# Query and key columns by dimension, and stacking loads of 8 KB runs in two halves

### Which function is being tuned?

```python
def _L0_attn_a_ref(hidden_states, Wq, bq, Wk, bk, Wv, bv, Wo, bo):
    nh, hd = (16, 16)
    def proj(W, bias):
        y = hidden_states @ W.T + bias
        return y.reshape(b, s, nh, hd).transpose(0, 2, 1, 3)
    q, k, v = proj(Wq, bq), proj(Wk, bk), proj(Wv, bv)
    scores = jnp.einsum('bhqd,bhkd->bhqk', q, k) / scale
    scores = jnp.where(causal[None, None], -jnp.inf, scores)
    attn = jax.nn.softmax(scores, axis=-1)
    out = jnp.einsum('bhqk,bhkd->bhqd', attn, v)
    ...
    return out @ Wo.T + bo
x = x + _L0_attn_a_ref(_layernorm(x, axis=-1), ...)
x = x + _L0_ffn_ref(_layernorm(x, axis=-1), ...)
x = x + _L0_attn_b_ref(_layernorm(x, axis=-1), ...)
x = x + _L0_ffn_ref(_layernorm(x, axis=-1), ...)
```

### What was edited?

The host's weights are unchanged. At the start GpSimd copies the columns of Wq and Wk so that, within each half of 8 heads, columns go by dimension and then head (the bias is loaded in that order). A dimension's 8 heads then lie next to each other in the scratch, 8 KB in one run. The stacked rows are ordered in three groups: query parts 0, 1, 2 against key part 0 (48 rows), query parts 0, 1 against key part 1 (32 rows), query part 0 against key part 2 (16 rows); the key part is broadcast. Each half of the heads is loaded by six DMAs with a semaphore of its own; a half's loads wait for the scores of that half, and the maxima wait for one half before unit 0 and for the other before unit 22.

```diff
-PAIRS = ((0, 0), (0, 1), (1, 0), (1, 1), (0, 2), (2, 0))
-KROWS = len(PAIRS) * HD
+QRUNS, KRUNS = ((0, 3), (0, 2), (0, 1)), (0, 1, 2)
+KROWS = sum(n for _, n in QRUNS) * HD
...
-        NW = 7
+        NW = 5
...
+        HALF_UNITS = (0, len(units) // 2)
...
+        def stack_count(b, par):
+            return 16 * len(QRUNS) * (b - par + 2)
...
-            for i, w in enumerate(("Wq", "Wk", "Wv", "Wo")):
-                sp.dma_start(wqkvo[:, i], d[w].rearrange("(c p) n -> p c n", p=P)).then_inc(w_in, 16)
-            sp.dma_start(qkbias[:, :], d["bqk"]).then_inc(w_in, 16)
+            for i, w in enumerate(("Wq", "Wk")):
+                sp.dma_start(qk32[:, i, :], d[w].rearrange("(c p) n -> p c n", p=P)).then_inc(qk_in, 16)
+            for i, w in enumerate(("Wv", "Wo")):
+                sp.dma_start(wqkvo[:, 2 + i], d[w].rearrange("(c p) n -> p c n", p=P)).then_inc(w_in, 16)
+            sp.dma_start(qkbias[:, :], d["bqk"].rearrange("(g e) j -> e g j", e=HD)).then_inc(w_in, 16)
...
             def store_parts(b, par):
-                split, read = b + 1, 16 * 12 * (b - 1)
+                split, read = b + 1, stack_count(b - 2, par)
                 sp.compute_val(read)
                 sp.wait_ge(qk_part3, split)
                 if not isinstance(b, int) or b >= 2:
-                    sp.wait_ge(stacked, read)
+                    sp.wait_ge(stacked[par][0], read)
+                    sp.wait_ge(stacked[par][1], read)
                 sp.dma_start(scr[par].rearrange("s j p t -> p s j t"), parts[:, :, :, :]).then_inc(parts_out, 16)
 
             def stack(b, par):
-                written, used = 16 * (b + 1), NH * (b - 1)
-                sp.compute_val(used)
+                written = 16 * (b + 1)
+                sp.compute_val(written)
                 sp.wait_ge(parts_out, written)
-                if not isinstance(b, int) or b >= 2:
-                    sp.wait_ge(pv_done, used)
-                for n, (kp, qp) in enumerate(PAIRS):
-                    r = slice(HD * n, HD * n + HD)
-                    sp.dma_start(QS[par][r], scr[par, qp, 0:2].rearrange("m (g e) t -> e (m g) t", e=HD)).then_inc(stacked, 16)
-                    sp.dma_start(KS[par][r], scr[par, kp, 2:4].rearrange("m (g e) t -> e (m g) t", e=HD)).then_inc(stacked, 16)
+                for m in range(2):
+                    if not isinstance(b, int) or b >= 2:
+                        sp.wait_ge(sc_psum, 3 * (NH * (b - 2) + 8 * (m + 1)))
+                    heads = slice(8 * m, 8 * m + 8)
+                    r = 0
+                    for (first, n), part in zip(QRUNS, KRUNS):
+                        q = scr[par, first:first + n, m].rearrange("s (e g) t -> s e (g t)", e=HD)
+                        k = scr[par, part:part + 1, 2 + m].rearrange("s (e g) t -> s e (g t)", e=HD)
+                        sp.dma_start(QS[par][r:r + n * HD, heads].rearrange("r g t -> r (g t)"), q).then_inc(stacked[par][m], 16)
+                        sp.dma_start(KS[par][r:r + n * HD, heads].rearrange("r g t -> r (g t)"),
+                                     k.to_broadcast([n, HD, 8 * S])).then_inc(stacked[par][m], 16)
+                        r += n * HD
...
+            pool.wait_ge(qk_in, 32)
+            for i in range(2):
+                for c in range(HC):
+                    nc.gpsimd.tensor_copy(wqkvo[:, i, c, :].rearrange("p (m e g) -> p m e g", m=HC, e=HD),
+                                          qk32[:, i, c * H:(c + 1) * H].rearrange("p (m g e) -> p m e g", m=HC, e=HD)).then_inc(by_dim, 1)
...
             def maxima(b, par):
-                pe.wait_ge(stacked, 16 * 12 * (b + 1))
                 for u in range(len(units)):
+                    if u in HALF_UNITS:
+                        pe.wait_ge(stacked[par][HALF_UNITS.index(u)], stack_count(b, par))
                     unit(b, par, u)
                 turn_maxima(b)
...
             def attend(b, par, nxt, more):
                 pe.wait_ge(m_stacked, 16 * SPLITS * (b + 1))
                 for h in range(NH):
-                    if nxt and h == FIRST_SLOT:
-                        pe.wait_ge(stacked, 16 * 12 * (b + 2))
                     todo = list(unit_range(h)) if nxt else []
 
                     def ahead(n):
 
                         for u in todo[:n]:
+                            if u in HALF_UNITS:
+                                pe.wait_ge(stacked[1 - par][HALF_UNITS.index(u)], stack_count(b + 1, 1 - par))
                             unit(b + 1, 1 - par, u)
                         del todo[:n]
...
             pe.wait_ge(w_in, 16 * NW)
+            pe.wait_ge(by_dim, 2 * HC)
```

More of the change, by code:

```diff
@@ L139, in build_attention @@
         w_in = sem("w_in")
+        qk_in = sem("qk_in")
+        by_dim = sem("by_dim")
         ones_set = sem("ones_set")
@@ L153, in build_attention @@
         parts_out = sem("parts_out")
-        stacked = sem("stacked")
+        stacked = [[sem(f"stacked{i}{m}") for m in range(2)] for i in range(2)]
         v_psum = sem("v_psum")
```

### What did one profiled run look like?

One profiled execution on the slowest core, in us unless ns is written; L12 is line 12 of the kernel. 1 busy time (PEld: TensorE's weight loads), 2 busy tenths in 40 slices (PEclk: granted clock), 3 DMA queues, 4 the chain that ended last, 5 costly groups with the idle time before them and its releaser, 6 DMA issues. The chain is left out here.

```text
span 2724.5 us, 29506 instructions
## 1 busy us (share of the span) xinstructions
PE 2024.2 (74%) x8480; PEld 1100.0 (40%) x8481; DVE 1327.5 (49%) x2188; ACT 852.7 (31%) x1617; POOL 640.2 (23%) x657
## 2 busy tenths in 40 slices
PE   3586775876877399999837578777776459999960
PEld 1244443433444166666512223333332236666630
DVE  4554453454442111111128999999999521111123
ACT  1142332432433122222242455534543112222210
POOL 0001011011011111111157243244343211111136
PEclk9598987988988699999967788887897679999985
DMA  5905415326320531111123000000000061111115
GB/s 142 104 1 86 64 23 87 54 33 86 56 32 16 171 105 46 44 44 46 37 52 87 0 10 6 16 16 16 0 16 16 31 228 44 46 45 45 45 58 152
DMA packets 98558, 150.36 MB, mean 55 GB/s; under 512 B 14464, under 2 KB 72640, under 8 KB 98368
## 3 DMA queue, kind: packets, MB, share of 16 engines
q1 hardware_dynamic: 72352, 77.85, 15.4%
q0 software_dynamic: 26112, 71.34, 8.3%
HBM read 93.17 MB, written 55.57 MB: 55 GB/s over the span
## 5 line engine op out<-in xcount | busy, mean ns | idle before, releaser
L1741 PE MATMUL ma_yp<-ma_hC,cf 128*128 128x512 f32 x512 | 328.8, 776 | 176.8 <-DVE ma_hC L1626 176.0
L1140 DVE TENSOR_TENSOR f_hid<-f_gate,f_up_p 128x512 f32<-128x512 f32 x144 | 99.1, 688 | 520.1 <-PE f_up_p L1185 520.1
L1616 DVE TENSOR_TENSOR_SCAN ma_hs<-ma_dA,ma_dBx 128x1024 f32<-128x1024 f32 x128 | 306.9, 2398 | 28.0 <-ACT ma_dA L1552 28.0
L419 DVE TENSOR_REDUCE rowmax<-mx 128x1 f32<-128x384 f32 (+3 forms) x352 | 212.1, 639 | 221.6 <-PE mx L563 217.3
L350 ACT ACTIVATE probs<-sc 128x384 f32<-128x384 f32 (+1 forms) x384 | 184.2, 528 | 308.6 <-PE sc L593 306.9
L1180 PE MATMUL f_gate_p<-f_w,f_exT 128*128 x576 | 275.1, 600 | 2.1 <-ACT f_exT L1114 1.3
L1203 PE MATMUL f_out_p<-f_w,f_hT 128*128 x1152 | 272.7, 380 | 1.5 <-ACT f_hT L1122 1.5
L1185 PE MATMUL f_up_p<-f_w,f_exT 128*128 x576 | 272.3, 595 | 0.0
L1741 PEld LDWEIGHTS ma_yp<-ma_hC,cf 128*128 128x128 f32 x512 | 109.5, 232 | 329.0 <-DVE ma_hC L1626 233.2
L1203 PEld LDWEIGHTS f_out_p<-f_w,f_hT 128*128 128x128 f32 x1152 | 207.8, 190 | 25.2 <-issue 2.9
L1100 POOL DMA_DIRECT2D expert_rows_out<-f_yo x136 | 74.4, 547 | 553.9 <-DVE f_yo L1135 540.7
(11 more groups left out here) (200 smaller groups left out, 2684.8 us busy)
## 6 DMA issues: line engine op xcount, KB each, us to landing
f_w<-in_w_dram SPq DMA_DIRECT2D x48, 512.0 KB, 4.8
f_xin<-expert_rows_in POOLq DMA_DIRECT2D x144, 128.0 KB, 2.3
expert_rows_out<-f_yo POOLq DMA_DIRECT2D x144, 128.0 KB, 2.0
qk_parts<-parts SPq DMA_DIRECT2D x8, 1536.0 KB, 6.1
QS<-qk_parts SPq DMA_DIRECT2D x48, 256.0 KB, 14.6
KS<-qk_parts SPq DMA_DIRECT2D x48, 256.0 KB, 16.9
out_dram<-x SPq DMA_DIRECT2D x16, 256.0 KB, 2.3
x<-in_hidden_dram SPq DMA_DIRECT2D x1, 3072.0 KB, 15.1
```

Source lines behind the costliest of these rows:

```text
L419: nc.vector.tensor_reduce(rowmax[:, i, h:h + n], mx[u % 2][:, 0:n * (i + 1) * P].rearrange("p (h k) -> p h k", h=n), AX.X, ALU.max).then_i ...
L1616: nc.vector.tensor_tensor_scan(hs[n % 2][:, :, :].rearrange(flat), dA[n % AHEAD][:, :, :].rearrange(flat), dBx[n % 2][:, :, :].rearrange(f ...
L1741: last = nc.tensor.matmul(yp[:, c, :], ident, hC[n % 2][:, c, :], start=n == 0, stop=n == NS - 1)
```

### How long did it take before?

| | |
|---|---|
| median of 3 runs | 2729.44 us (2726.53 to 2732.67) |
| the profiled execution | 2726.05 us |
| its span | 2724.5 us |
| TensorE busy, matmul | 2024.2 us, 74% |
| VectorE busy | 1327.5 us, 49% |
| ScalarE busy | 852.7 us, 31% |
| GpSimd busy | 640.2 us, 23% |
| mean granted TensorE clock | 0.862 |

### What was predicted before the run?

TensorE's waits for the stacking loads were taken as the bound, then VectorE's slot placing; 6 x 11 + 12 + 15 = 93 us of gain led to a forecast of 2637 us, between 2618 and 2665.

### Faster or slower?

The edit hardly moved the run time (+0.49%).

| | before | after |
|---|---|---|
| median of 5 runs | 2729.31 us | 2742.74 us (2737.96 to 2744.01) |
| ratio, 95% interval | | 1.0049 [1.0038, 1.0061] |
| span of the profiled execution | 2724.5 us | 2741.2 us |
| TensorE busy, matmul | 2024.2 us | 2024.2 us |
| first scores of batch 0 start | 132.96 us | 165.03 us |

The kernel became half a per cent slower. The last two rows say where: batch 0's scores start 32 us later, the eight batches behind them take 13 us less (797.5 us before, 784.3 after), and the rest of the program follows 19 us late.

What follows compares the result with a forecast made beforehand.

Steps and rivals of the forecast that it cites:

- half 0 land 15.7 us after its issue: Stacking loads: at the old rate half 0 takes 15.7 us, landing near 331, before TensorE wants it at 334.5.
- longer runs should only help: Stacking loads: the longer runs can only improve on the old rate of 3 MB in 31.5 us.
- The slower way that the prediction named: Stacking loads: too few DMA engines, half the rate, half 1 some 17 us late seven times, about 2850 us; slower 0.04.
- the prediction's sum: Attention stage gain: 6 x 11 + 12 for the first batch pair + 15 of the 16.7 = 93 us.
- seven waits of 12 us: TensorE waiting for stacked rows before the next batch's maxima: 12.57 us, seven times, 60.5 + 24.6 = 85.1 us.
- VectorE, placing the router's slots, would end last: Attention stage: VectorE finishes slots at about 337.6, maxima now begin at 348.64, so some 11 us of each 12 come out.
- The few us of clock: TensorE: shorter idle stretches may also spare it some low clock, a few us.
- The copies on GpSimd: Kernel start: four copies beside VectorE's memsets, before the first projection, cost nearly nothing.

### Why was the prediction wrong?

**The main cause.** Five sixths of the stacked rows (48 and 32 of 96) are now loaded by two or three of the 16 DMA engines, so that half the bytes take nearly as long as all of them did (29.5 us against 31.6), and what stands behind these loads comes late: the kernel took 2742.74 us instead of 2729.31. The outermost count of those loads is the number of parts, 3 or 2, and while they ran the busy share of the 16 engines was 0.19, what three engines give, at 70 GB/s, where the kernel before kept all 16 busy at 109 GB/s. With the 16 dimensions put outermost and nothing else changed, all 16 were busy at 161 GB/s and the kernel took 2657.27 us instead of 2742.74. With outermost counts of 8 and 4 the share was 0.49 and 0.25, and the time 2659.33 and 2684.07 us. The Trainium skill, "DMA: Bandwidth & Descriptors", section "Why a DMA increments its semaphore by 16 and not by 1", says that a load uses the largest number of engines up to 16 that divides the slowest dimension of both its sides that isn't of size 1. By that rule 3 parts into 48 rows give 3 engines and 2 parts into 32 rows give 2, and the shares above agree.

**The step that failed.** The prediction let half 0 land 15.7 us after its issue, at the old rate, and said that longer runs should only help. It landed after 29.5 us, since the rate fell with the number of engines. The diff showed it: the source began with `s`, the parts, and the broadcast with `n`. Both sides' outermost dimension had to be read before a rate was carried over from loads that began with 16 dimensions.

**Where the time went.** With half 0 alone taking nearly as long as both halves had, TensorE's wait for the stacked rows shrank only from about 12 to 8 or 9 us in most batches and grew to 13.85 and 2.63 in the last; in sum it did not shrink at all, 77.2 us before and 78.2 after. The loss came from elsewhere: three small loads with the rows of batch 0's maxima stood in SyncE's queue and on the DMA engines behind batch 1's loads, and TensorE waited 36.2 us for them where it had waited 7.83. With these three issued ahead of batch 1's loads they cost 7.78 us, 16.15 us came back as a wait for batch 1's rows at head 5 of batch 0, and the kernel took 2733.35 us. The prediction never looked at what else is in that queue.

**The slower way that the prediction named**, loads on too few DMA engines at half the old rate, was the right mechanism and nearly the right rate for half 0 (29.5 us for half the bytes), but it was priced at 2850 us and given 4 chances in 100. The price was too high because it let half 1 land 31 us behind half 0 and charged 17 us for it in seven batches. It landed within 21 us of half 0 in batch 0 (90.23 and 110.70), and TensorE waited for it in two batches, 4.16 and 2.63 us.

**A term counted twice.** Even with the 16 dimensions outermost and the loads on 16 engines the gain was 72.6 us by the medians (2729.87 to 2657.27) and not the 93 of the prediction's sum. The sum took seven waits of 12 us, from 60.5 us on TensorE's matmuls and 24.6 us on its weight loads. These are the same waits seen from the engine's two sides: the timeline of the kernel before has five, and the weight loads' 24.6 us are the last two of them, 11.83 and 12.79 us.

```profile
244.20 0.60 PE L591 MATMUL sc<-QS,KS 99*128 99x512 bf16 x1 [12.02 <-DMA KS<-qk_parts]
...
441.57 1.94 PE L988 MATMUL misc<-cf,f_xh 128*128 128x128 f32 x8 [17.48 <-DVE f_xh L840]
...
557.20 0.60 PE L591 MATMUL sc<-QS,KS 99*128 99x512 bf16 x1 [11.46 <-DMA KS<-qk_parts]
658.92 0.10 PEld L591 LDWEIGHTS sc<-QS,KS 99*128 99x128 bf16 x1 [11.83 <-DMA KS<-qk_parts]
658.93 0.61 PE L591 MATMUL sc<-QS,KS 99*128 99x512 bf16 x1 [11.72 <-DMA KS<-qk_parts]
760.31 0.11 PEld L591 LDWEIGHTS sc<-QS,KS 99*128 99x128 bf16 x1 [12.79 <-DMA KS<-qk_parts]
760.32 0.61 PE L591 MATMUL sc<-QS,KS 99*128 99x512 bf16 x1 [12.69 <-DMA KS<-qk_parts]
```

With the 12.57 at 347.04 the five matmul waits are 60.5 us. The first pair of batches had no such wait, and the batch at 441.57 had another, of 17.48 us, for VectorE after the loop's jump back. With the 16 dimensions outermost that one stayed, at 15.61 and 12.70 us in two profiles; with the slow loads of the change it was 3.71. Five waits of which about 10.9 us come out (an undisturbed batch took 91.9 us instead of 102.8, from store to store of the parts), 14.0 us by which the first scores start earlier (132.96 to 118.97) and 1.9 us at the jump make 70.4 us; in these two profiles the first expert stage starts 70.1 us earlier (930.43 to 860.34).

**What held.** The prediction said that VectorE, placing the router's slots, would end last once the loads are fast. With the 16 dimensions outermost it does, and in an ordinary batch 2.46 us of wait are left for it. The few us of clock came too: up to the first expert stage TensorE's matmuls took 624.0 us instead of 630.2, at a mean granted clock of 0.88 instead of 0.85. The copies on GpSimd, 2.25 us from 13.89 us on, end long before the first projection at 37 us. With 16 engines the splitting in halves alone, with 1 KB runs and no copies, took 2655.94 us, and the 8 KB runs in three groups with one wait for both halves 2667.21 us: each removes most of the same wait, so the two together, 2657.27 us, bring hardly more than one.

### What carries over to other kernels?

Read a load's outermost dimension on both sides before pricing it: sources and broadcasts that begin with a count of 2 or 3 moved at less than half the rate of the same bytes with 16 outermost (70 against 161 GB/s), and the busy share of the DMA engines showed it at once. Count a wait once, on the matmul or on the weight load, and list its occurrences in the timeline before multiplying. When loads become slower or faster, ask what else stands in their queue: here the rows of the maxima, and, as far as the idle times tell, the instructions of an engine that has just jumped back.

### What did the runs show of the hardware?

- After the loop's jump back VectorE idled twice with nothing in the profile to wait for, 7.29 and 7.23 us in one profile and 5.15 and 6.94 in another, while 16 DMA engines carried stacking loads. It idled once, 2.38 and 2.75 us, when the loads were issued later, and not at all with the loop written out, which made the fastest kernel, 2640.86 us against 2653.48. The Trainium skill, "Runtime: NRT & Kernel Launch", section "Instruction fetch mechanics", says that a taken branch out of the window held on chip forces a fetch before the engine goes on. The traces agree with that. That the fetch queues behind the loads is inferred from the idle times; no row shows the fetch itself.
- Throughput did not grow in step with the number of engines: 82 GB/s on 4, 141 on 8, 161 on 16 (118 on 8 and 155 on 16 over 14 and 16 us instead of 8). And 16 busy engines moved different rates: 109 GB/s with 1 KB runs into 16 rows, 120 with 8 KB runs into 16 rows, 161 with 8 KB runs in loads of 48 and 32 rows with a broadcast. So run length alone brought little, and what limits each stays open; it cost little here, since 8 engines took 2659.33 us and 16 took 2657.27, intervals overlapping.
